# First weight block in four one-chunk transfers, context tokens in two halves around the first of them, waits chunk by chunk

**Profile.** One profiled execution on the slowest core, in us unless ns is written; L12 is line 12 of the kernel. 1 busy time (PEld: TensorE's weight loads), 2 busy tenths in 40 slices (PEclk: granted clock), 3 DMA queues, 4 the chain that ended last, 5 costly groups with the idle time before them and its releaser, 6 DMA issues.

```text
span 140.4 us, 2102 instructions; the slowest of 8 cores (138.7 to 140.4 us)
## 1 busy us (share of the span) xinstructions
PE 130.1 (93%) x760; PEld 112.8 (80%) x760; DVE 102.6 (73%) x106; ACT 96.4 (69%) x157; POOL 23.8 (17%) x25
## 2 busy tenths in 40 slices
PE   5349999999999899989999999999999999999991
PEld 5249999976787688868888888888888888889891
DVE  0105115379989886999999779967996798999552
ACT  3200122479969969999888988898889699991300
POOL 2002003011021000300030003000830087700320
PEclk9999999999999999999999999999999999999999
DMA  5999999999999999999999999999999995000002
GB/s 121 163 405 363 320 317 338 353 341 325 328 372 346 334 323 361 348 331 346 348 333 304 308 326 301 317 358 354 315 348 350 339 310 124 0 0 5 0 0 75
DMA packets 7223, 38.42 MB, mean 274 GB/s; under 512 B 937, under 2 KB 1198, under 8 KB 3118
## 3 DMA queue, kind: packets, MB, share of 16 engines
q1 hardware_dynamic: 7200, 38.29, 82.9%
q10 hardware_dynamic: 14, 0.00, 0.0%
HBM read 38.03 MB, written 0.26 MB: 273 GB/s over the span
## 4 chain that ended last, share of the span: by engine, by line
PE 72%; DVE 9%; ACT 6%; DMA 6%; issue 5%; SPq 0%; ACTq 0%
DVE w_lo L695 6%; DMA stage<-weights_dram 6%; PE ps_pv L411 5%; PE ps_k L295 4%; PE ps_out L372 4%; ACT w_hi L540 4%; PE ps_k L322 3%; PE ps_v L317 3%; PE ps_q L317 3%; PE ps_v L318 3%; PE ps_q L318 3%; PE ps_out L367 3%; PE ps_v L322 3%; PE ps_q L322 3%; PE ps_out L369 3%
## 5 line engine op out<-in xcount | busy, mean ns | idle before, releaser
L695 DVE TENSOR_TENSOR w_lo<-stage,w_hi 128x2048 fp32r<-128x2048 f32 (+1 forms) x33 | 68.1, 2085 | 11.3 <-ACT w_hi L540 11.3
L540 ACT CAST w_hi<-stage 128x2048 fp32r<-128x2048 f32 (+1 forms) x33 | 55.3, 1710 | 0.0
L254 POOL TENSOR_TENSOR bias_mask<-bias_stage,mask_add 128x512 f32<-128x512 f32 x8 | 10.3, 1290 | 84.4 <-DVE scores L703 71.3
L589 ACT ACTIVATE prob<-scores,neg_max 128x128 f32<-128x128 f32 x32 | 12.5, 394 | 2.5 <-DVE neg_max L706 2.5
L317 PE MATMUL ps_v<-w_hi,cx_hi_t 128*128 128x512 f32 x32 | 13.3, 417 | 0.0
L318 PE MATMUL ps_v<-w_hi,cx_lo_t 128*128 128x512 f32 x32 | 12.6, 393 | 0.0
L367 PE MATMUL ps_out<-w_hi,at_hi_t 128*128 128x512 f32 x28 | 11.3, 403 | 0.0
L369 PE MATMUL ps_out<-w_hi,at_lo_t 128*128 128x512 f32 x28 | 10.9, 390 | 0.0
L295 PE MATMUL ps_k<-cx_t,stage 128*128 128x128 f32 x32 | 6.3, 385 | 4.4 <-DMA stage<-weights_dram 4.4
L317 PE MATMUL ps_k<-w_hi,cx_hi_t 128*128 128x512 f32 x24 | 9.9, 414 | 0.2 <-ACT w_hi L540 0.2
L317 PE MATMUL ps_q<-w_hi,xn_hi_t 128*128 128x512 f32 x24 | 9.9, 414 | 0.0
(11 more groups left out here) (148 smaller groups left out, 240.6 us busy)
## 6 DMA issues: line engine op xcount, KB each, us to landing
stage<-weights_dram SPq DMA_DIRECT2D x31, 1024.0 KB, 19.3
bias_stage<-bias_dram SPq DMA_DIRECT2D x8, 256.0 KB, 18.6
stage<-weights_dram SPq DMA_DIRECT2D x2, 512.0 KB, 8.1
stage<-w_t_dram SPq DMA_DIRECT2D x1, 1024.0 KB, 21.7
cx_t<-ctx_t_dram SPq DMA_DIRECT2D x1, 256.0 KB, 3.2
x_tok<-x_dram SPq DMA_DIRECT2D x1, 256.0 KB, 8.8
lora_b_sb<-lora_bt_dram SPq DMA_DIRECT2D x1, 256.0 KB, 14.7
lora_a_t<-lora_a_dram SPq DMA_DIRECT2D x1, 256.0 KB, 16.9
```

Of the source, the lines that this page charges most:

```text
L540: a.copy(w_hi[:, m % RING, own, :], stage[:, n % STAGES, own, :]).then_inc(part_hi, 1)
L589: last = a.activation(prob[:, j, :], scores[:, j, :], ACT.Exp, bias=neg_max[:, j:j + 1], scale=1.0, accum_out=row_sum[:, j:j + 1])
L695: v.tensor_tensor(w_lo[:, m % RING, own, :], stage[:, n % STAGES, own, :], as_f32(w_hi[:, m % RING, own, :]), ALU.subtract).then_inc(part_ ...
```

**Starting point.**

| | us |
|---|---|
| median of 3 runs | 142.21 (141.94 to 142.61) |
| the profiled execution's own time | 142.19 |
| its span on the slowest core | 140.4 (cores 138.7 to 140.4) |
| PE busy | 130.1 (93%) |
| DVE, ACT, POOL busy | 102.6, 96.4, 23.8 |
| DMA | 38.42 MB, mean 274 GB/s |

**Reference program.**

```python
h = rmsnorm(layernorm(x)) * ln_weight
q = h @ w_q.T                                  # 32 heads of 128
k = ctx @ w_k.T; v = ctx @ w_v.T
p = softmax(where(mask, q @ k.T + position_bias, -inf))
x = x + tanh(g_xattn) * (layernorm(x) + (p @ v) @ w_out.T)
x = x + tanh(g_ffn) * (layernorm(x) @ W.T + bias + lora(layernorm(x)))
```

**Modification.** The context goes in two transfers of two chunks (128 KB each) and k0 in four transfers of one chunk (256 KB each), each with a semaphore of its own. The order on the queue is context half, chunk 0, context half, chunk 1, chunk 2, chunk 3, x. Block k1 goes in two halves. TensorE waits for the context half and the chunk that the next products read; ScalarE, which rounds the context, waits for both halves. Since the stage buffer of k1 no longer counts on its old semaphore, `landed` gives a smaller count for that buffer. The amount of data and the products are as before.

```diff
--- before.py
+++ after.py
@@ -59,7 +59,7 @@
 
 def landed(n):
 
-    return 16 * (n // STAGES + (n % STAGES != 0))
+    return 16 * (n // STAGES + (n % STAGES > 1))
 
 
 def gated_block(nc, x, ctx_t, mask, g_xattn, g_ffn, bias, ln_w, weights, lora_a, lora_bt, w_t, ffn_bias, lora_w, out):
@@ -127,9 +127,11 @@
         ps_zt = (ps_q, ps_pt)
         ps_last, ps_f = (ps_k, ps_v), (ps_s, ps_turn)
 
-        x_in, cx_in, mask_in, rows_in, ffn_bias_in, lora_in = (
-            sem(n) for n in ("x_in", "cx_in", "mask_in", "rows_in", "ffn_bias_in", "lora_in"))
-        first_in = [sem(f"first_in{h}") for h in range(2)]
+        x_in, mask_in, rows_in, ffn_bias_in, lora_in = (
+            sem(n) for n in ("x_in", "mask_in", "rows_in", "ffn_bias_in", "lora_in"))
+        first_in = [sem(f"first_in{c}") for c in range(NC)]
+        second_in = [sem(f"second_in{h}") for h in range(2)]
+        cx_half_in = [sem(f"cx_half_in{i}") for i in range(2)]
         stage_in = [sem(f"stage_in{i}") for i in range(STAGES)]
         bias_in = [sem(f"bias_in{i}") for i in range(2)]
         out_stored = sem("out_stored")
@@ -174,7 +176,9 @@
         def wait_block(engine, n, c):
 
             if n == 0:
-                engine.wait_ge(first_in[c // 2], 16)
+                engine.wait_ge(first_in[c], 16)
+            elif n == 1:
+                engine.wait_ge(second_in[c // 2], 16)
             else:
                 engine.wait_ge(stage_in[n % STAGES], landed(n))
 
@@ -186,7 +190,6 @@
                     sp.wait_ge(bm_ready, g - 1)
                 sp.dma_start(bias_stage[:, g % 2, :, :], bias[g]).then_inc(bias_in[g % 2], 16)
 
-            sp.dma_start(cx_t[:, :, :], ctx_t).then_inc(cx_in, 16)
             for n, block in enumerate(BLOCKS):
                 kind, g = block
                 source = w_t if kind == "f" else weights[n]
@@ -198,10 +201,17 @@
                     else:
                         sp.wait_ge(block_used, n - STAGES + 1)
                 if n == 0:
+
+                    for c in range(NC):
+                        if c < 2:
+                            own = slice(2 * c, 2 * c + 2)
+                            sp.dma_start(cx_t[:, own, :], ctx_t[:, own, :]).then_inc(cx_half_in[c], 16)
+                        sp.dma_start(stage[:, 0, c, :], source[:, c, :]).then_inc(first_in[c], 16)
+                    sp.dma_start(x_tok[:, :], x).then_inc(x_in, 16)
+                elif n == 1:
                     for h in range(2):
                         own = slice(2 * h, 2 * h + 2)
-                        sp.dma_start(stage[:, 0, own, :], source[:, own, :]).then_inc(first_in[h], 16)
-                    sp.dma_start(x_tok[:, :], x).then_inc(x_in, 16)
+                        sp.dma_start(stage[:, 1, own, :], source[:, own, :]).then_inc(second_in[h], 16)
                 else:
                     sp.dma_start(stage[:, n % STAGES, :, :], source).then_inc(stage_in[n % STAGES], 16)
                 if block == ("q", 0):
@@ -291,6 +301,8 @@
                 n = PLACE[kind, g]
                 for c in chunks:
                     wait_block(pe, n, c)
+                    if n == 0 and c % 2 == 0:
+                        pe.wait_ge(cx_half_in[c // 2], 16)
                     for j in range(HG):
                         last = t.matmul(bank[:, head(j)], stage[:, n % STAGES, c, head(j)], tokens[:, c, :],
                                         start=c == 0 and j == 0, stop=c == NC - 1, skip_group_check=True)
@@ -419,7 +431,6 @@
             pe.wait_ge(pool_step, 2)
             warm(WARM_UP)
 
-            pe.wait_ge(cx_in, 16)
             keys_turned(0)
             pe.wait_ge(rows_in, 64)
             t.matmul(ps_gate, ones[0:1, :], gate_row[:, :], start=True, stop=True)
@@ -600,7 +611,8 @@
             act.dma_start(gate_row[:, 0:1], g_xattn.unsqueeze(0)).then_inc(rows_in, 16)
             act.dma_start(gate_row[:, 1:2], g_ffn.unsqueeze(0)).then_inc(rows_in, 16)
             act.dma_start(rows[NC:NC + 1, :], lora_w.rearrange("p o -> o p")).then_inc(rows_in, 16)
-            act.wait_ge(cx_in, 16)
+            act.wait_ge(cx_half_in[0], 16)
+            act.wait_ge(cx_half_in[1], 16)
             a.copy(cx_hi[:, :, :], cx_t[:, :, :]).then_inc(cx_hi_done, 1)
             turned_kt(0)
             turned_kt(1)
```

**Forecast.** The prediction took TensorE to bound the kernel from its first real product on: 1.5 us gained at k0's end, less a little for packets and the slowest core, made 1.3 us, so 140.9 us, range 139.7 to 142.4.

**After the run.** Change in run time: +0.58%.

The changed kernel took 143.25 us (median of 20 runs, 142.15 to 143.91), against 142.35 us for the kernel before (20 runs, 141.88 to 143.00). The ratio is 1.0058, with a 95% interval of 1.0042 to 1.0073: slower by 0.9 us, where 1.3 us of gain was forecast. The profiled execution took 142.66 us by itself, so this profile shows one of the better runs of the changed kernel.

The account below looks back on a forecast made before the run.

Parts of the forecast that it names:

- taken off for more, smaller packets and for the slowest core: Whole kernel: a little taken off the 1.5 us gain, 0.2 us, leaving 1.3 us.
- TensorE bounds the kernel from its first real product on and nothing later waits for a landing, so an earlier start reaches the end: From k0 to the tail: TensorE busy almost without a break from 9.03 us, so the start's gain arrives nearly whole.
- the slack that was to hold a shift of 1.5 us: Blocks after k0: landings were expected early enough that work shifted 1.5 us earlier would still not wait for them.
- The queue is full later, so landings don't move up: Later blocks: the queue is full at 330 GB/s around 30 us, so their landings come no earlier; nothing waits for one.
- Chunk 0 lands at about 6 us, chunk 1 at 9: Start of k0: chunk 0 estimated between two landings at 3.93 and about 9 us; chunk 1 closes the same 768 KB.
- k0 ends 1.5 us earlier, at 13.7 us instead of 15.3: End of k0: chunk 0 done before chunk 1 lands, the other three chunks take 4.7 us from 9.0 us.
- The way to the other side: Start: smaller packets land chunk 1 and x a microsecond later, TensorE idles mid-k0; about 143.0 us; slower by over 0.5%: 0.07.

**Why the prediction was wrong.**

Blocks are named as in the order of the queue: k0 is the first weight block, k1, q0 and q1 follow, and v0 is the first one that ScalarE has to split before TensorE can use it. Means are over the eight cores of one profiled execution of each kernel.

The main cause: in its first 8 us the changed kernel moves 0.81 MB instead of 1.17 MB for each core, and the weight stream never makes up those 0.36 MB. v0 landed at 25.6 us instead of 24.1 us. ScalarE waited 7.6 us for weight blocks instead of 1.7 us, from v0 on, and from the end of k0's products to VectorE's last instruction on x the kernel took 123.8 us instead of 123.0. With q1 and two bias tiles left out of the stream of both kernels, 1.3 MB of it ahead of v0, these waits vanished and the changed kernel took 141.83 us against 141.97 us: the loss of 0.9 us was gone. The gain of 1.3 us was not there even then, because k0's products did not end earlier.

Two steps failed. k0 was to end 1.5 us earlier and ended 0.1 us earlier; the time behind it was to grow by 0.2 us, taken off for more, smaller packets and for the slowest core, and grew by 0.7 us. Together they are 1.9 of the 2.2 us between the forecast and the measured time, and the wider scatter of the cores is the rest: the mean span rose by 0.6 us, the slowest core by about 0.9.

- **TensorE bounds the kernel from its first real product on and nothing later waits for a landing, so an earlier start reaches the end.** This is the step that turned the sign. It was read from one core, the slowest, on which ScalarE never waited for a block. On the seven others of the kernel before it waited 0.7 to 3.9 us in all, and v0 came 0.5 to 1.3 us late for it on six of them. On those cores the transfers were the limit already, so the slack that was to hold a shift of 1.5 us did not exist there. Core 4, laid beside itself in the two profiles, shows it: k0's products ended 1.7 us earlier, and v0 was rounded 1.4 us later. There is a second limit ahead of v0: in the kernel before with q1 and the two bias tiles left out, k0 ended at 11.75 us on one core, and TensorE then waited 1.38 us for k1.
- **The queue is full later, so landings don't move up.** That held, and it should have been put as a question: landings moved back. The stream was behind by 0.36 MB at 8 us, by 0.35 at 24 us and by 0.52 at 60 us, and the cores moved 322 to 347 GB/s in each of the stretches 30 to 60, 60 to 90 and 90 to 115 us, with no gap in which to catch up. The HBM Reference of the Trainium skill, section Specifications (TRN2), gives about 358 GB/s as a core's share when both cores of a pair stream; these rates lie a little under it, while the 404 to 435 GB/s of the kernel before from 8 to 10 us are above it.
- **Chunk 0 lands at about 6 us, chunk 1 at 9.** Both mis-sized, and chunk 0 is the one that counted. Chunk 0 landed at 8.2 us in the mean, and TensorE began then, 0.55 us earlier than before and not 3 us. Chunk 1, which closes the first 768 KB, landed at 9.6 us, and those bytes had landed at 8.6 us before. The estimate lay between two landings on a line of bytes, but the early packets cost time each and not by their size: the first 128 of k0 took 378 ns with 2 KB and 458 ns with 4 KB.
- **k0 ends 1.5 us earlier, at 13.7 us instead of 15.3** (which is 1.6 us). It ended at 14.4 us instead of 14.5 in the mean of the cores. The 15.3 us were those of the slowest core. The forecast let chunk 1 set the end, but its late landing did not bind: TensorE was still busy with chunk 0, and on one core of eight alone it waited for chunk 1, some 1.1 us. What binds is the start at 8.2 us and the 6.2 us that the 32 products take from there (the forecast had read 6.25 us for them). Before, they took 5.8 us from 8.75 us. They are 0.21 us apart until 13.1 us in the mean and 0.11 us from there, and before they changed at 12.9 us, so most of the earlier start went into more products at the slow spacing. On core 4 the change came at 11.4 us, the end of a stretch with a granted clock of 0.50, instead of 13.6 us, and k0 ended 1.7 us earlier; on core 1 it came at 13.5 us instead of 11.3, and k0 ended 1.2 us later. Why it comes when it does is not shown.
- **The way to the other side.** Smaller packets on the slow young queue were named and priced at 143.0 us, near the 143.25 measured, and were given little chance. Their first half came true: chunk 1 and x landed 1.0 us later (9.6 for 8.6 and 11.5 for 10.6). But the cost was put in the wrong place, in idle time of TensorE in the middle of k0, which seven of eight cores did not have; k0 ended no later. The packets cost bytes of the stream, and the bill came at v0, 17 us later. So the nearness of 143.0 is luck.
- **The split of the loss.** With k0's four chunks alone the kernel took 142.56 us, and with the rest of the change alone 142.46 us, against 142.20 us. Each part costs about 0.3%, but with intervals of 0.04 to 0.51% and 0.08 to 0.48%. k0 in four transfers of whole 8 KB rows moved 1.35 MB by 8 us, more than before, so it is not the number of k0's transfers; that kernel took 143.71 us because TensorE had to wait until 10.3 us for all of k0.

What stays open is why the early packets are slow at all, and a part of the 0.7 us that k0 cost in two transfers of interleaved chunks. In the rest of the change the halved context, its place in the queue and the halved k1 were not tried one by one.

**What to carry to other kernels.**

Before an earlier start is counted as a gain, take the wait for transfers on every core, not on the slowest alone: where a stream of loads is full from start to end, bytes that are not moved in the first microseconds are lost for good, and a finer first transfer can cost the stream more than it gives the first product. To see whether a loss is the stream's, leave some loads out of both kernels ahead of the suspected block and compare the two again; here, where the stream was 0.35 MB late, 0.26 MB ahead of v0 left 0.58 of the 0.90 us (a fall not clear of the scatter), and 1.3 MB closed the distance.

**What the runs showed of the hardware.**

- The first 128 packets of k0 are two to four times as slow as later ones: 458 ns for 174 ns (4 KB), 378 for 91 (2 KB), and 615 ns where they are 8 KB, against 327 ns for the 8 KB packets of the next blocks. The figures are means of one profiled execution; in the traces of three related kernels the first 128 took 283 to 412 ns with 4 KB, and in three others 329 to 408 ns with 2 KB, so the two sizes hardly differ. The slow packets ended 5.9, 3.8, 5.2 and 5.3 us after the queue's first one with 4 KB, 5.4, 5.4, 4.8 and 5.2 us with 2 KB and 7.1 us with 8 KB. Where k0 went in two transfers of interleaved chunks, two packets of 2 KB from each row, the first 128 took 200 ns each, so the second in a row seems cheap; that is read from one profile and wasn't tested further.
- A transfer ends with its slowest share: on the slowest core before, 1.7 MB had been started by 8.9 us, and the first 768 KB of the order was only then all there. The page DMA: Bandwidth & Descriptors of the Trainium skill, section Queues, rings and completion order, says that a load is split over up to 16 engines and that completion is not first in, first out. The trace agrees as far as these two numbers go.
- k0's products come 0.21 us apart at first and 0.11 us apart later, also where TensorE has no gap between them. The moment of the change differs from core to core, 11.3 to 14.1 us before and 11.4 to 15.0 us after, and k0 ended at 13.5 to 15.3 us and at 13.4 to 15.4 us.
- The cores scatter more after the change, compared with the 22 runs of the kernel before that were made beside the experiments: the spans of one run differ by a standard deviation of 0.80 us among the eight cores, against 0.51 us before. So the mean span rose by 0.57 us (139.70 to 140.27), but the slowest core's, which is the metric, by 1.0 us (140.40 to 141.39).
